# Reordered start of a two-layer attention kernel: norms, spreads and local outputs in other places

## The edit

Only the order of calls, one semaphore, and the queues of some DMAs change; every computation stays. The two spread functions move out of the SyncE block and take the engine as an argument. The bias gets its own semaphore and is loaded ahead of the weights.

```diff
@@ -146,6 +146,7 @@
         s_const = sem("s_const")
         s_turn = sem("s_turn")
         s_group = sem("s_group")
+        s_bias = sem("s_bias")
         s_wqkv, s_wp, s_wqk1, s_wv1 = sem("s_wqkv"), sem("s_wp"), sem("s_wqk1"), sem("s_wv1")
         s_ident = sem("s_ident")
         s_wmax = sem("s_wmax")
@@ -300,6 +301,28 @@
             eng.nop(nofuse=True)
             eng.dma_start(dst[2 * j:2 * j + 2].rearrange("t p c -> p t c"), y[:, 2 * j:2 * j + 2, :]).then_inc(b_out[j], 16)
 
+        def k_spread(eng, b, c):
+
+            eng.wait_ge(a_ke, nth(b, 4, 2 * c + 2))
+            eng.nop(nofuse=True)
+
+            after(eng, a_o, nth(b, 1, 0))
+            eng.nop(nofuse=True)
+            cols = slice(c * CHUNK, (c + 1) * CHUNK)
+            for r in range(4):
+                rows = slice(32 * r, 32 * r + 32)
+                eng.dma_start(diag[rows, :, r, cols], qkT[rows, 2:4, cols]).then_inc(a_kd[c], 16)
+
+        def p_spread(eng, b, c, ws=range(4)):
+
+            eng.wait_ge(a_pt, nth(b, 2, c + 1))
+            eng.nop(nofuse=True)
+            eng.wait_ge(a_s, nth(b, 2, 2))
+            eng.nop(nofuse=True)
+            for w in ws:
+                rows = slice(32 * w, 32 * w + 32)
+                eng.dma_start(diag[rows, c, w, :], pT[rows, c, :]).then_inc(a_pd[c], 16)
+
         def a_regroup(eng, b, rs):
 
             eng.wait_ge(a_ol, nth(b, 2, 2))
@@ -341,32 +364,10 @@
                 sp.dma_start(q_stack[64:96, :], qk_hl[0:32, :]).then_inc(b_stack, 16)
                 sp.dma_start(k_stack[0:32, :], qk_hl[64:96, :]).then_inc(b_stack, 16)
 
-            def k_spread(b, c):
-
-                sp.wait_ge(a_ke, nth(b, 4, 2 * c + 2))
-                sp.nop(nofuse=True)
-
-                after(sp, a_o, nth(b, 1, 0))
-                sp.nop(nofuse=True)
-                cols = slice(c * CHUNK, (c + 1) * CHUNK)
-                for r in range(4):
-                    rows = slice(32 * r, 32 * r + 32)
-                    sp.dma_start(diag[rows, :, r, cols], qkT[rows, 2:4, cols]).then_inc(a_kd[c], 16)
-
-            def p_spread(b, c):
-
-                sp.wait_ge(a_pt, nth(b, 2, c + 1))
-                sp.nop(nofuse=True)
-                sp.wait_ge(a_s, nth(b, 2, 2))
-                sp.nop(nofuse=True)
-                for w in range(4):
-                    rows = slice(32 * w, 32 * w + 32)
-                    sp.dma_start(diag[rows, c, w, :], pT[rows, c, :]).then_inc(a_pd[c], 16)
-
             def first(i, b, o, m, f):
-                if m: p_spread(i + 1, 0)
+                if m: p_spread(sp, i + 1, 0)
                 if o: store_pair(sp, i - 1, 0)
-                if m: p_spread(i + 1, 1)
+                if m: p_spread(sp, i + 1, 1)
                 for j in (1, 2):
                     if o: store_pair(sp, i - 1, j)
 
@@ -374,8 +375,8 @@
                 more = f and not (isinstance(i, int) and i + 3 >= IMAGES)
                 if m: a_regroup(sp, i + 1, range(4))
                 if more and not m: load(i + 3)
-                if f: k_spread(i + 2, 0)
-                if f: k_spread(i + 2, 1)
+                if f: k_spread(sp, i + 2, 0)
+                if f: k_spread(sp, i + 2, 1)
                 if more and m: load(i + 3)
                 if m: b_stacks(i + 1)
 
@@ -386,17 +387,16 @@
             load(1)
             sp.wait_ge(s_pool, 2)
             sp.nop(nofuse=True)
-            k_spread(0, 0)
-            k_spread(0, 1)
-            p_spread(0, 0)
-            p_spread(0, 1)
-            k_spread(1, 0)
-            k_spread(1, 1)
+            k_spread(sp, 0, 0)
+            k_spread(sp, 0, 1)
+            p_spread(sp, 0, 0, (0, 1))
+            p_spread(sp, 0, 1, (0, 1))
+            k_spread(sp, 1, 0)
             a_regroup(sp, 0, (0, 1))
             load(2)
-            p_spread(1, 0)
-            p_spread(1, 1)
             b_stacks(0)
+            p_spread(sp, 1, 0)
+            p_spread(sp, 1, 1)
             all_steps(sp, first, second)
 
             for j in range(4):
@@ -738,16 +738,17 @@
             for c in range(CHUNKS):
                 b_project_qk(0, True, c)
             transposes("a", 2, range(4))
-            b_project_v(0, range(4))
-            for it in range(3):
+            b_project_v(0, (0, 1))
+            group_mean("a", 2)
+            b_project_v(0, (2, 3))
+            group_var("a", 2)
+            for it in range(5):
                 b_energy(0, it, True)
-            group_mean("a", 2)
             a_output(1, True, 0)
-            b_energy(0, 3, True)
-            group_var("a", 2)
+            for it in (5, 6):
+                b_energy(0, it, True)
             a_output(1, True, 1)
-            for it in range(4, 8):
-                b_energy(0, it, True)
+            b_energy(0, 7, True)
             all_steps(pe, first, second)
 
 
@@ -882,9 +883,9 @@
 
             act.dma_start(xin[:, TPC:, :], x_v[0, TPC:].rearrange("t p c -> p t c")).then_inc(a_load[1], 16)
             act.dma_start(group_avg[:], group_d).then_inc(s_group, 16)
+            act.dma_start(bias[:], b_proj.rearrange("(o n) -> o n", o=1).broadcast_to([P, CH])).then_inc(s_bias, 16)
             act.dma_start(wqkv_f, w_qkv.rearrange("(a p) n -> p a n", p=P)).then_inc(s_wqkv, 16)
             act.dma_start(masks[:], masks_d).then_inc(s_const, 16)
-            act.dma_start(bias[:], b_proj.rearrange("(o n) -> o n", o=1).broadcast_to([P, CH])).then_inc(s_const, 16)
             act.dma_start(gam[:], gamma.rearrange("(o n) -> o n", o=1).broadcast_to([P, 1])).then_inc(s_const, 16)
             act.dma_start(wv1_f, wv1.rearrange("(a p) n -> p a n", p=P)).then_inc(s_wv1, 16)
 
@@ -905,19 +906,23 @@
             a_copy_v(0, (0, 1))
             weights_high(range(1, 5))
             a_copy_v(0, (2, 3))
-            normalise("a", 1)
+            normalise("a", 1, (0,))
             a_exponential(0, 0)
+            normalise("a", 1, (1,))
             a_exponential(0, 1)
             a_copy_q(1, 0)
             a_copy_q(1, 1)
+            p_spread(act, 0, 0, (2, 3))
+            p_spread(act, 0, 1, (2, 3))
             a_out_high(0)
+            k_spread(act, 1, 1)
             a_copy_v(1, (0, 1))
             a_regroup(act, 0, (2, 3))
             a_copy_v(1, (2, 3))
             a_exponential(1, 0)
             copy_T("b", 0, range(4))
+            normalise("b", 0)
             a_exponential(1, 1)
-            normalise("b", 0)
             b_qk_high(0)
             copy_T("a", 2, range(4))
             b_v_high(0, range(4))
@@ -1129,13 +1134,13 @@
                 return last
 
             stats("a", 0)
+            group_mean("a", 0)
             weight_maximum(slice(0, 1))
-            group_mean("a", 0)
+            group_scale("a", 0)
             weight_maximum(slice(1, 5)).then_inc(s_wmax, 1)
             dve.wait_ge(s_turn, 16)
             nc.vector.tensor_copy(ident_h[:], ident[:]).then_inc(s_ident, 1)
-            group_scale("a", 0)
-            dve.wait_ge(s_const, 48)
+            dve.wait_ge(s_const, 32)
             dve.wait_ge(s_wmaxT, 1)
             link(nc.vector.tensor_reduce(wmax_all[:], pb[0:5, 0, 0:P], X, ALU.max))
             link(nc.vector.tensor_scalar(wmax_all[:], wmax_all[:], 1e-30, 2.0, ALU.max, ALU.mult))
@@ -1175,26 +1180,24 @@
             a_out_low(0, 1)
             a_maximum(1, 0)
             a_residual(0, range(4))
-            a_maximum(1, 1)
             stats("b", 0)
             group_mean("b", 0)
             a_row_sum(1, 0)
             group_scale("b", 0)
+            a_maximum(1, 1)
+            b_norm_split(0)
+            b_qk_low(0)
+            stats("a", 2)
+            b_v_low(0, (0, 1))
+            group_mean("a", 2)
             a_row_sum(1, 1)
-            b_norm_split(0)
+            b_v_low(0, (2, 3))
+            group_scale("a", 2)
+            b_maximum(0, 0)
             a_transpose(1, 0)
+            b_maximum(0, 1)
             a_transpose(1, 1)
-            b_qk_low(0)
-            b_v_low(0, (0, 1))
-            stats("a", 2, (0,))
-            b_v_low(0, (2, 3))
-            b_maximum(0, 0)
-            stats("a", 2, (1,))
-            b_maximum(0, 1)
-            group_mean("a", 2)
-            b_maximum(0, 2)
-            group_scale("a", 2)
-            for it in range(3, 8):
+            for it in range(2, 8):
                 b_maximum(0, it)
             b_max_split(0)
             all_steps(dve, first, second)
@@ -1270,7 +1273,7 @@
             nc.gpsimd.memset(minus_half[:], -0.5).then_inc(s_pool, 1)
             nc.gpsimd.memset(diag[:], 0.0).then_inc(s_pool, 1)
             pool.wait_ge(s_pool, 2)
-            pool.wait_ge(s_const, 48)
+            pool.wait_ge(s_bias, 16)
             add_bias(0)
             rstd("a", 0)
             a_norm_low(0, range(CHUNKS))
@@ -1287,6 +1290,8 @@
             a_probabilities(0, 1)
             add_bias(1)
             rstd("b", 0)
+            pool.wait_ge(n_["b"]["nl"], 4)
+            pool.nop(nofuse=True)
             a_probabilities(1, 0)
```

## The program it belongs to

```python
# x: (8 images, 32, 32, 256); all float32
def _L0(x):                       # "a": attention inside windows of 32 tokens, 8 heads
    qkv = einsum('bnwc,cd->bnwd', x, w_qkv).reshape(batch, nw, w, 3, heads, dh)
    q, k, v = transpose(qkv, (3, 0, 4, 1, 2, 5))
    attn = softmax(einsum('bhnqd,bhnkd->bhnqk', q, k) * dh ** -0.5)
    return einsum('bnwc,cd->bnwd', einsum('bhnqk,bhnkd->bhnqd', attn, v), w_proj) + b_proj
def _L1(x):                       # "b": attention over all 1024 tokens of an image
    q, k, v = x @ Wq, x @ Wk, x @ Wv          # widths 32, 32, 256
    return gamma * (softmax(einsum('bid,bjd->bij', k, q)) @ v)
def _gn(v): ...                   # mean and variance of each of 32 groups of 8 channels, per image
x = x + _L0(_gn(x))
x = x + _L1(_gn(x))
```

## Baseline

| | before |
|---|---|
| median of 3 runs | 681.19 us |
| the profiled execution's own time | 680.34 us |
| its span | 678.6 us |
| TensorE busy, whole span | 594.0 us (88%) |
| TensorE busy, first 120 us | 79.31 us |
| VectorE busy, first 120 us | 68.21 us |
| mean granted TensorE clock, whole span | 0.947 |
| granted clock in 15 to 20 us | 0.50 |
| granted clock in 65 to 70 and 75 to 80 us | 0.68 and 0.66 |
| granted clock in 95 to 105 us | 0.50 |
| landing of the last spread of image 1's keys | 2.85 us, to 74.77 us |
| maximum of image 0's last energies ends | 134.95 us |

### One profiled run, no edit

How to read it: one execution, slowest core, us unless ns; L and a number is a source line. 1 busy time by engine, 2 the same in 40 slices (tenths; PEclk the granted TensorE clock), 3 DMA queues, 4 the chain that set the end, 5 groups by cost and what they waited for, 6 DMA issues and landing times.

```text
span 678.6 us, 15147 instructions
## 1 busy us (share of the span) xinstructions
PE 594.0 (88%) x5859; PEld 429.7 (63%) x5859; DVE 474.0 (70%) x765; ACT 349.0 (51%) x486; POOL 196.3 (29%) x194
## 2 busy tenths in 40 slices
PE   2797827699999999999999999999999999649987
PEld 2464714347776686767775777578676767427756
DVE  4553387567877888687868786887869784764562
ACT  2762233466438751885358643865188514641463
POOL 6432050403244204503351324321450242001303
PEclk8799878779999999999999999999999999779989
DMA  5222413034132232233224313223323132201101
GB/s 165 75 48 65 125 62 86 1 78 108 27 95 78 63 103 72 68 82 94 63 68 108 93 24 93 81 68 90 79 67 75 33 78 68 66 1 39 49 0 63
DMA packets 40308, 47.53 MB, mean 70 GB/s; under 512 B 6848, under 2 KB 32320, under 8 KB 40256
## 3 DMA queue, kind: packets, MB, share of 16 engines
q1 hardware_dynamic: 35792, 42.42, 23.9%
q10 hardware_dynamic: 4464, 4.39, 1.9%
HBM read 10.09 MB, written 8.39 MB: 27 GB/s over the span
## 4 chain that ended last, share of the span: by engine, by line
PE 67%; DVE 16%; ACT 7%; issue 5%; DMA 2%; SPq 2%; POOL 0%; DVEq 0%; ACTq 0%; POOLq 0%
PE pb L274 10%; PE pb L275 9%; PE pb L276 9%; PE pa L274 6%; PE pa L276 6%; PE pa L275 6%; PE pa L541 5%; PE pb L607 4%; DVE max_neg L1034 4%; PE pa L508 4%; PE pb L589 3%; PE pa L429 2%; DVE ast L936 2%; ACT e L833 2%; DVE bst L936 2%
## 5 line engine op out<-in xcount | busy, mean ns | idle before, releaser
L274 PE MATMUL pb<-v_h,e_h 128*128 128x257 f16 x464 | 127.4, 275 | 0.0
L276 PE MATMUL pb<-v_h,e_l 128*128 128x257 f16 x464 | 126.4, 272 | 0.0
L275 PE MATMUL pb<-v_l,e_h 128*128 128x257 f16 x464 | 126.1, 272 | 0.0
L1034 DVE TENSOR_REDUCE max_neg<-pb 128x1 f32<-128x1024 f32 x64 | 77.5, 1211 | 53.6 <-PE pb L589 53.2
L1049 DVE TENSOR_TENSOR e_l<-e,e_h 128x1024 f16<-128x1024 f32 x64 | 77.9, 1224 | 21.1 <-ACT e L833 19.6
L842 ACT ACTIVATE qk_h<-pb,y_fac 128x256 f32<-128x256 f32 x58 | 27.5, 474 | 109.9 <-DVE y_fac L1056 109.6
L1248 POOL TENSOR_TENSOR y<-qk_h,y 128x256 f32<-128x256 f32 x64 | 46.3, 726 | 117.7 <-ACT qk_h L842 117.6
L833 ACT ACTIVATE e<-pb,f_energy 128x1024 f32<-128x1024 f32 x64 | 71.3, 1114 | 16.7 <-PE pb L607 16.7
L1229 POOL TENSOR_TENSOR xb<-xin,bias 128x2048 f32<-128x2048 f32 x8 | 36.2, 4527 | 142.3 <-DVE x L1014 138.9
L1234 POOL TENSOR_TENSOR before_turn<-before_turn,a_rinv 128x1024 f32<-128x1024 f32 x16 | 30.7, 1922 | 93.0 <-DVE a_rinv L995 93.0
L832 ACT ACTIVATE e_h<-pb,f_energy 128x1024 f16<-128x1024 f32 x40 | 44.5, 1114 | 21.3 <-PE pb L607 21.3
(11 more groups left out here) (152 smaller groups left out, 1376.5 us busy)
## 6 DMA issues: line engine op xcount, KB each, us to landing
diag<-qkT SPq DMA_DIRECT2D x64, 128.0 KB, 2.4
diag<-turned SPq DMA_DIRECT2D x64, 128.0 KB, 2.4
xin<-in_x SPq DMA_DIRECT2D x15, 512.0 KB, 4.8
turned<-before_turn SPq DMA_DIRECT2D x120, 64.0 KB, 2.0
out<-y SPq DMA_DIRECT2D x24, 256.0 KB, 2.1
out<-y ACTq DMA_DIRECT2D x8, 256.0 KB, 2.1
q_stack<-qk_hl SPq DMA_DIRECT2D x8, 128.0 KB, 2.3
k_stack<-qk_hl SPq DMA_DIRECT2D x8, 128.0 KB, 2.3
```

The source lines that it names most:

```text
L274: nc.tensor.matmul(out_ap, lh, rh, start=start, stop=False)
L275: nc.tensor.matmul(out_ap, lh, rl, start=False, stop=False)
L276: return nc.tensor.matmul(out_ap, ll, rh, start=False, stop=stop)
L1034: nc.vector.tensor_reduce(max_neg[:, it:it + 1], pb[:, 0:2, :].rearrange("p a n -> p (a n)"), X, ALU.max, negate=True).then_inc(b_max, 1)
```

## A guess before measuring

TensorE bounds the loop, but the first 135 us are a latency chain through VectorE, ScalarE and DMA. Gains of 2, 2.5, 0.5, 3.3 and 1 us sum to 9.3, less 0.8: 672.7 us, range 669.0 to 677.0 us.

## Timing with the edit

The kernel now needs 1.0% less time.

The changed kernel took 674.88 us (median), the kernel before 682.15 us on the same chip; their ratio is 0.9898, 95% interval 0.9876 to 0.9919, so 5.5 to 8.5 us less, 7.0 us in the middle. One of the changed kernel's 14 executions took 893.81 us at a mean granted clock of 0.65 and is left out of the ratio. The other 13 lie between 671.49 and 678.94 us, so stages of 1 to 3 us are read here from the traces. The execution profiled after took 673.91 us, its span is 672.1 us (before 680.34 and 678.6).

A forecast was written before the change was run, and what follows sets the result against it.

The forecast's parts named there:

- the norm of image 0 in b: Statistics ahead of a maximum and subtraction, about 1.3 us; low part 2.28 to about 0.7 us; TensorE's 7.7 us wait shrinks 3.3 us.
- Spreads of probabilities on two queues: Image 0's probabilities: TensorE's second wait, about 2.2 us, nearly goes; first probabilities come about 0.5 us later; net 2.5 us.
- The start: Two weights' maxima (1.61, 1.44 us) leave the chain to the first normalise; weights' scales only some 0.6 us earlier; 2 us.
- Spread of keys: Image 1's keys land sooner, but ScalarE's four issues delay its value copies and the local regroup then bounds; 0.5 us.
- Stacks, energies and outputs: Earlier stacks, and outputs moved behind energies, save about 1 us, as transposes now stand between maxima.
- The deduction for waits that reappear: 0.8 us taken off the summed 9.3 us gain for waits that reappear.

## Review

### Why the prediction was right, and where a step of it was wrong

The kernel became faster because the fill, its first 135 us, is a chain of short waits, and the change took 7.9 us out of it: the same last step of the fill starts at 127.05 us in place of 134.98 us. The loop behind it has the same code, and 6.5 us of the lead are left at the end of the profiled execution. Two pieces are shown by putting them back: the order around image 0's norm in b (3.3 to 3.5 us) and the second queue for the spreads (2.3 us). By the ratio of the executions the gain is 7.0 us (ratio 0.9898, 0.9876 to 0.9919); predicted were 672.7 us from 681.19 us, a gain of 8.5 us, within a range of 669.0 to 677.0 us that holds the measured 674.88 us.

- **The largest piece, the norm of image 0 in b: right for the stage, but the wait was mis-sized.** From the first residual to the first high part of q and k it took 22.11 us before and 18.80 us after, 3.3 us less, as predicted. With the whole order around that norm put back, and GpSimd free to multiply at once, it took 22.32 us. The prediction put all 3.3 us into TensorE's wait of 7.7 us for the low parts, but this wait shrank by 1.8 us only, to 5.9 us: the 1.2 us from taking the statistics ahead of a maximum and a subtraction came ahead of it. The low part fell from 2.28 to 0.69 us, as predicted, since GpSimd multiplies the probabilities behind the split. Its explicit wait is not the main reason: with that wait taken away alone, only 0.5 us came back. With the second row sum of image 1 and its exponential ahead of the split as well, the 2.28 us came back in full. While both are late, GpSimd's second multiplication can't start. Whether the explicit wait alone would do with both early was not run.
- **Spreads of probabilities on two queues: right.** Predicted 2.5 us, measured 2.7 us from the first copy of keys to the high part of the local outputs (37.39 against 34.70 us). With all spreads back on one queue it was 37.03 us, so 2.3 us are the second queue's. The second wait of TensorE went away, and the 128 output matmuls took 3.70 us in place of 1.96 and 2.76 us with that wait between; the granted clock in 65 to 70 us is 0.87, before 0.68. The 0.5 us that the prediction set against it, for the later first probabilities, are there too (0.46 us).
- **The start: the step that failed, in size and in what it named as the cost.** Predicted 2 us, measured 0.97 us at the first copy of keys, and 0.13 to 1.45 us in the five experiments that start with the same code (the first projection starts 0.8 to 1.5 us earlier in all six, and its first matmuls take 0.39 us each or, at the lower clock, about 0.6 us). The prediction saw two maxima of the weights as what delays the norm, and said that the weights' scales would come 0.6 us earlier. The norm came 2.27 us earlier, but 1.64 us of that are a tiny subtraction that took 1.80 us before, beside GpSimd's addition of the bias, and 0.16 us after, with that addition out of its way: the bias's own semaphore and earlier load, which the prediction doesn't count. The scales came 0.38 us later. GpSimd's low part, now earlier, fell on VectorE's 5 by 5 diagonal and stretched it from 0.22 to 1.22 us. With the low part held back the diagonal took 0.22 us and the scales came 0.85 us sooner, but the low part then stretched the weights' own low part from 1.82 to 2.45 us, so that only 0.22 us were left at the first projection: the collision had moved.
- **Spread of keys: near in size, but not shown.** Predicted 0.5 us, measured 0.35 us to the first residual (15.25 less 14.90 us). With all spreads back on one queue this distance was 14.99 us, and in five other kernels with the changed order here it lies between 13.80 and 16.38 us. So the agreement may be luck. TensorE's wait of 2.2 us for the landing was traded for one of 2.6 us on the value copies; the score matmuls behind it took 3.70 us in place of 5.37 us, part of which ran at the lower clock.
- **Stacks, energies and outputs: near in size, but not shown.** Predicted 1 us, measured 0.6 us (7.93 less 7.32 us). From the high part to the first maximum it took 0.9 us more than before, with a row sum and image 2's norm standing ahead of VectorE's low parts of the values; kernels with the same order here had 10.80 to 11.74 us, and the one before 10.82 us. From the first maximum to the last split it was 18.71 us in place of 20.24 us, but 18.85 to 22.43 us in five other kernels with the same order, as the 128 output matmuls ran at one clock or the other. With the outputs alone moved back, the first output waited 2.26 us for its spread: with the transposes between the maxima it belongs behind the later energies, for some 1.6 us by an estimate from executions with outputs of equal length.
- **The deduction for waits that reappear: near in size, with no wait behind it that was named.** The prediction took off 0.8 us. The fill gave 7.9 us of the 9.3 us summed, and most of what is missing is the start's; the lead fell by 1.4 us more in the later images of the profiled execution. The distance from image 6's split to image 7's ranges from 65.3 to 67.5 us over seven executions with equal code there (66.6 us in this one), so that loss is no cost that the change is shown to have. The deduction covered most of what the start lacked, which is not what it was made for; that is luck.

### What to carry to other kernels

In a fill, follow the chain stage by stage and compare distances between the same two instructions in both traces; executions that spread over 7 us can't resolve a stage of 1 to 3 us. But take the same distance from several kernels whose order is the same there: one stage gave 18.80 or 18.81 us four times, another between 18.71 and 22.43 us. Look for tiny operations with long times in the chain: a subtraction of 128x2 values that took 1.80 us held 1.64 of the 2.27 us that the first norm gained. When an operation is moved earlier, list what its consumers on GpSimd will then run beside: here a low part that came 2.3 us sooner cost the other branch 1.0 us. An order that decides when another engine may start (the row sum with its exponential) can be worth more than an explicit wait (1.6 against 0.5 us).

### What the runs showed of the hardware

VectorE stands still beside GpSimd in some operations, tiny ones too. A 128x2 subtraction took 1.80 us in place of 0.16 us, ending with GpSimd's addition of the bias. A 5x5 multiplication took 1.22 us in place of 0.22 us beside a GpSimd subtraction of 1.16 us; a 128x512 subtraction of two inputs took 2.28 us in place of 0.69 us beside multiplications of 3.96 us. A maximum over PSUM (1.22 us), a subtraction with one input in PSUM (1.22 us) and four statistics (2.46 us) were not touched: they ran at that length in the kernel before while GpSimd added the bias from 86.58 to 91.11 us. The page "SBUF — State Buffer" of the Trainium skill, section "Who interferes with whom", says that the two engines share a pair of ports as an exclusive lock, that copies, casts, tensor_scalar and operations with two SBUF inputs can meet it, and that tensor_reduce doesn't. This trace agrees, with the numbers just given.

The granted clock falls at other moments from one execution to the next: the same 64 float32 matmuls of the local outputs took 1.95 us, 2.89 us or 3.64 us in kernels whose order is the same there. With both halves at 3.64 us the stretch from the first maximum to the split was 22.11 us (GpSimd's wait taken away) against 18.71 us with 2.89 and 1.95 us.
